# A graph layer and an expert layer on one core: first expert prepared in the last graph stage, second norm later in each stage, row data copied in the middle of a block

**Profiler page.** The page is one execution under the profiler, slowest core; times in us unless marked ns, Lnnn a source line. Parts: engine busy times, 40 slices in busy tenths (PEclk is TensorE's granted clock), DMA queues, the critical chain, the costliest instruction groups (busy, mean ns, idle before and its releaser), DMA issues. The chain is left out here.

```text
span 1177.4 us, 24685 instructions
## 1 busy us (share of the span) xinstructions
PE 1032.2 (88%) x8618; PEld 990.9 (84%) x8619; DVE 687.3 (58%) x1798; ACT 527.6 (45%) x1259; POOL 307.0 (26%) x342
## 2 busy tenths in 40 slices
PE   1635999999999999999999989972899999999997
PEld 1325899998989999899999989961899999999997
DVE  6987566656566665756666553123455555555554
ACT  4631344353433435344342523212466666665664
POOL 6130000202011020211202021021356565546633
PEclk9857899999999999999999999555899999999999
DMA  7431000101011010101101010005736672745712
GB/s 250 120 125 44 1 20 9 46 1 45 4 42 37 10 45 1 45 8 38 42 5 45 1 36 18 11 22 171 197 74 154 179 195 36 185 102 123 184 33 36
DMA packets 66316, 80.75 MB, mean 69 GB/s; under 512 B 9334, under 2 KB 57824, under 8 KB 66108
## 3 DMA queue, kind: packets, MB, share of 16 engines
q1 hardware_dynamic: 40924, 48.87, 13.8%
q0 software_dynamic: 25312, 30.80, 12.0%
HBM read 58.16 MB, written 22.37 MB: 68 GB/s over the span
## 5 line engine op out<-in xcount | busy, mean ns | idle before, releaser
L210 PE MATMUL bank<-hTh,w_ihh 128*128 128x250 f32 (+1 forms) x624 | 193.9, 311 | 4.4 <-DVE hTl L1549 4.3
L674 POOL DMA_INDIRECT rows_d<-rows,posu x50 | 64.4, 1288 | 458.7 <-DVE posu L1527 367.1
L212 PE MATMUL bank<-hTh,w_ihl 128*128 128x250 f32 (+1 forms) x624 | 180.8, 290 | 0.0
L211 PE MATMUL bank<-hTl,w_ihh 128*128 128x250 f32 (+1 forms) x624 | 180.6, 289 | 0.0
L2022 DVE TENSOR_TENSOR gTl<-bank,gTh 128x256 fp32r<-128x256 f32 x224 | 94.8, 423 | 139.5 <-ACT gTh L1884 133.4
L722 ACT ACTIVATE counts<-bank 128x450 f16<-128x450 f32 x175 | 95.7, 548 | 133.7 <-PE bank L882 127.7
L882 PE MATMUL bank<-oh_k,oh_a 125*128 125x225 f16 x1050 | 139.0, 270 | 16.8 <-DVE oh_k L1235 16.8
L892 PE MATMUL bank<-counts,xn 128*128 128x250 f16 (+1 forms) x1300 | 149.8, 268 | 2.3 <-issue 2.3
L1235 DVE TENSOR_TENSOR oh_k<-iota_row,k_tab 125x1356 f16<-125x1356 f16 x175 | 149.9, 856 | 0.0
L1878 ACT ACTIVATE bank<-bank,colsT 128x256 f32<-128x256 f32 x224 | 100.1, 447 | 102.0 <-PE bank L212 81.1
L210 PE MATMUL bank<-xTh,w1h 128*128 128x256 f32 x448 | 129.6, 289 | 10.9 <-POOLq L1793 4.5
(11 more groups left out here) (245 smaller groups left out, 2244.8 us busy)
## 6 DMA issues: line engine op xcount, KB each, us to landing
raw_e<-in_L_ffn_W SPq DMA_DIRECT2D x32, 512.0 KB, 6.5
x_blk<-rows_d SPq DMA_DIRECT2D x29, 260.0 KB
w1h<-in_L_ffn_W POOLq DMA_DIRECT2D x7, 1024.0 KB, 9.3
w2h<-in_L_ffn_W POOLq DMA_DIRECT2D x7, 1024.0 KB, 11.8
raw<-in_L_gnn_W_ih SPq DMA_DIRECT2D x6, 512.0 KB, 3.7
xn_row<-xn_d SPq DMA_DIRECT2D x12, 250.0 KB
x_row<-in_x SPq DMA_DIRECT2D x12, 250.0 KB
out<-x SPq DMA_DIRECT2D x12, 250.0 KB
```

Of the source, the lines that this page charges most:

```text
L210: nc.tensor.matmul(out, lh, rh, start=start, stop=False)
L211: nc.tensor.matmul(out, lh, rl, start=False, stop=False)
L212: return nc.tensor.matmul(out, ll, rh, start=False, stop=stop)
L674: pool.indirect_dma_start(out=rows_d, out_offset=bass.IndirectOffsetOnAxis(ap=posu[:, u, c:c + 1], axis=0), in_=rows[:, u, :], in_offset=N ...
```

**Old kernel.**

- time, median of 3: 1179.6 us (1178.98 to 1179.61)
- profiled execution: 1178.95 us, its span 1177.4 us
- busy share: TensorE, VectorE, ScalarE, GpSimd: 88%, 58%, 45%, 26%
- mean granted clock of TensorE: 0.937

**Computes.**

```python
xn  = layernorm(x)                                  # x: 3125 x 256
agg = segment_sum(xn[src], dst, 3125)               # 103125 edges
h   = relu(agg @ W_rel + b_rel + xn @ W_root)       # 512 wide
i, f, g, o = split(h @ W_ih.T + b_ih + b_hh, 4)
hl  = sigmoid(o) * tanh(sigmoid(i) * tanh(g))
x   = x + (hl @ W_fc + b_fc) + linear_attention(xn) # 8 heads of 32
t   = layernorm(x)                                  # input of the experts
top_p, top_idx = top_k(softmax(t @ Wr + br), 2)
xe  = layernorm(t) * ln_g[e] + ln_b[e]              # the second norm
y   = gelu(xe @ W1[e] + b1[e]) @ W2[e] + b2[e]      # 8 experts, 1024 wide
x   = x + sum over the two chosen experts of weight * y
```

**Modification.** Buffers of the first expert (`First`) are placed over tables that the graph part no longer reads after its last aggregation. In the last stage SyncE loads the first expert's weights and `b2`, ScalarE and VectorE split one quarter of the weights ahead of each gate group, and GpSimd fills the padding and small constants ahead of the last routing. VectorE builds the block tables right after the last positions, and SyncE stores the first padding, all ahead of the block boundary. In every stage the second of the two norms moves from ahead of the low part of `agg` to behind the low parts of `h`. In a block, `meta` of the next block is copied after the seventh of the eight low parts instead of at the block's end, with the row numbers kept in `row_f`.

```diff
@@ SyncE, last stage @@
+                else:
+                    sp.wait_ge(agg_ready, GROUPS)
+                    load_expert(sp, W1, W2, fe.raw, 0, keep.ld_raw_e[0])
+                    sp.dma_start(fe.b2_b[:, :], b2...broadcast_to(
+                        [P, EXPERTS * DIM])).then_inc(keep.ld_b2, 16)
...
             sp.wait_ge(st_x2[1], 16 * (GROUPS // 2) + 16)
+            sp.wait_ge(keep.tab_ready, 1)
+            sp.wait_ge(keep.moe_const, 1)
+            fill_end(sp, fe, rows_d, 0, keep.st_pad0)
@@ GpSimd, behind the stages @@
             each_stage(pool, stage)
+            pool.wait_ge(agg_ready, GROUPS)
+            last = Steps(pool, last_step)
+            g_.iota(fe.ecap[:, :], ...)
+            g_.iota(fe.steps[:, :], ...)
+            g_.iota(fe.numbers[:, :], ...)
+            last.did(g_.memset(fe.pad[:, :, :], 0.0))
+            last.settle()
+            g_.iota(fe.pad[:, :, DIM:DIM + 1], ...).then_inc(keep.moe_const, 1)
             route(None, GROUPS - 1, 0, TILES - FULL_GROUPS * TPG)
@@ ScalarE, gates(j) @@
+                    if not s.build_tiles:
+                        act.wait_ge(agg_ready, GROUPS)
+                        act.wait_ge(keep.ld_raw_e[0], 64)
+                        a_.activation(fe.weights(j)[0], fe.raw[:, j, :], ACT.Copy).then_inc(
+                            keep.w_hi0, 1)
...
             weights(GROUPS - 1, end.tiles)
+            a_.activation(fe.spare[:, :], ident[0:1, 0:1], ACT.Gelu)
@@ VectorE, a stage @@
                 if s.routes:
-                    normalise(r, 1 - s.parity, TPG, st)
+                    normalise(r, 1 - s.parity, TPG, st, 0)
                 late(s, 0)
                 dve.wait_ge(agg_hi, s.g + 1)
...
                     v_.tensor_tensor(hT[1][:, i, 0:n], h32[:, i % 2, 0:n], hT[0][:, i, 0:n],
                                      ALU.subtract).then_inc(h_lo, 1)
+                if s.routes:
+                    normalise(r, 1 - s.parity, TPG, st, 1)
 
                 def cell_out(j):
                     if j < HC - 1:
                         late(s, j + 1)
+                    if not s.build_tiles:
+                        dve.wait_ge(keep.w_hi0, j + 1)
+                        hi, lo = fe.weights(j)
+                        v_.tensor_tensor(lo, fe.raw[:, j, :], hi, ALU.subtract).then_inc(
+                            keep.w_lo, 1)
@@ VectorE, behind place() of the last nodes: the tables, moved from the expert part @@
+            dve.wait_ge(keep.moe_const, 1)
...
+            v_.tensor_copy(fe.tabi[:, :], tabf[:, :]).then_inc(keep.tab_ready, 1)
@@ expert part, SyncE @@
-            load_raw(0, 0)
-            sp.wait_ge(tab_ready, 1)
-            sp.wait_ge(moe_const, 1)
...
-            fill(0, st_pad0)
             sp.wait_ge(st_pad0, 16)
...
             load_block(0, 0)
             for e in range(1, EXPERTS):
-                fill(e, st_pad)
-            sp.dma_start(b2_b[:, :], ...).then_inc(ld_b2, 16)
+                fill_end(sp, fe, rows_d, e, st_pad)
@@ expert part, ScalarE @@
-            a_.activation(spare[:, :], ident[0:1, 0:1], ACT.Gelu)
-            act.wait_ge(ld_raw_e[0], 64)
-            for j in range(4):
-                if j == 2:
-                    act.wait_ge(tab_ready, 1)
-                    take_x(0)
-                    split_x(0)
-                a_.activation(first_weights(j)[0], raw[:, 0, j, :], ACT.Copy).then_inc(w_hi0, 1)
+            act.wait_ge(tab_ready, 1)
+            take_x(0)
+            split_x(0)
@@ expert part, VectorE, a block @@
+                        if m == MC // 2 + 2:
+                            take_meta(n + 1)
                         if m != MC // 2:
                             continue
                         dve.wait_ge(meta_taken, n + 1)
+                        st.did(v_.tensor_copy(row_f[:, :], meta[:, :, 0]))
...
-                    st.did(v_.tensor_copy(uid[:, :], meta[:, :, 0]))
+                    st.did(v_.tensor_copy(uid[:, :], row_f[:, :]))
...
-                    take_meta(n + 1)
```

More of the change, by code:

```diff
@@ L189, in program @@
                       for i in range(8)]
+        keep.tab_ready, keep.moe_const, keep.st_pad0, keep.ld_b2, keep.w_hi0, keep.w_lo = (
+            sem(n) for n in ("moe_tab", "moe_const", "st_pad0", "ld_b2", "w_hi0", "w_lo"))
+        keep.ld_raw_e = [sem(f"ld_raw_e{p}") for p in range(2)]
         gnn_phase(nc, sem, keep, xn_d, sums_d, rows_d, out, x, src, dst, W_rel, b_rel, W_root,
                   W_ih, b_ih, b_hh, W_fc, b_fc, kln_w, kln_b, vln_w, vln_b, Wr, br, ln_g, ln_b,
-                  b1)
+                  b1, W1, W2, b2)
         moe_phase(nc, sem, keep, rows_d, spare_d, W1, W2, b2, out)
@@ L203, in sbuf, with __init__, weights, load_expert @@
         return self.stack.enter_context(self.nc.sbuf_tensor(name, shape, dt))
+SUB = SLOTS // P
+LIST = MAXBLK + NODES // SLOTS + 2
+K_BLK, K_BASE, K_END, K_EXP = 0, EXPERTS, 2 * EXPERTS + 1, 3 * EXPERTS + 1
+MORE = NODES // SLOTS
+class First:
+    def __init__(self, m_, tag):
+        self.raw = m_.sbuf(tag + "raw_e0", [P, 4, RAW], F32)
+        self.w1 = [m_.sbuf(f"{tag}w1{q}0", [P, KC, FF], F32R) for q in "hl"]
+        self.w2 = [m_.sbuf(f"{tag}w2{q}0", [P, MC, DIM], F32R) for q in "hl"]
+        self.b2_b = m_.sbuf(tag + "b2_b", [P, EXPERTS * DIM], F32)
+        self.pad = m_.sbuf(tag + "pad", [P, SUB, ROW], F32)
+        self.ecap = m_.sbuf(tag + "ecap", [1, EXPERTS], F32)
+        self.steps = m_.sbuf(tag + "steps", [1, MORE], F32)
+        self.numbers = m_.sbuf(tag + "numbers", [1, LIST], F32)
+        self.tabf = m_.sbuf(tag + "tabf", [1, K_EXP + LIST], F32)
+        self.tabi = m_.sbuf(tag + "tabi", [1, K_EXP + LIST], I32)
+        self.spare = m_.sbuf(tag + "spare", [1, 1], F32)
+        self.over = m_.sbuf(tag + "over", [1, EXPERTS, MORE], F32)
+        self.past = m_.sbuf(tag + "past", [1, LIST, EXPERTS], F32)
+    def weights(self, j):
+        if j < 2:
+            return tuple(w[:, j, :] for w in self.w1)
+        return tuple(w[:, 4 * (j - 2):4 * (j - 1), :].rearrange("p m n -> p (m n)")
+                     for w in self.w2)
+def load_expert(eng, W1, W2, raw, e, signal):
+    for j in range(4):
+        if j < 2:
+            of = W1[bass.ds(e, 1), j * P:(j + 1) * P, :].rearrange("e p n -> p (e n)")
+            to = raw[:, j, :]
+        else:
+            r = (j - 2) * 4 * P
+            of = W2[bass.ds(e, 1), r:r + 4 * P, :].rearrange("e (m p) n -> p (e m) n", p=P)
+            to = raw[:, j, :].rearrange("p (m n) -> p m n", m=4)
+        eng.dma_start(to, of).then_inc(signal, 16)
+def fill_end(eng, first, rows_d, e, stored):
+    end = eng.value_load(first.tabi[0:1, K_END + e:K_END + e + 1], min_val=e * CAP,
+                         max_val=e * CAP + NODES)
+    eng.dma_start(rows_d[bass.ds(end, SLOTS), :].rearrange("(h p) f -> p h f", p=P),
+                  first.pad[:, :, :]).then_inc(stored, 16)
 def mm3(nc, out, lhs, rhs, start, stop):
@@ L215, in gnn_phase @@
 def gnn_phase(nc, sem, keep, xn_d, sums_d, rows_d, out, x, src, dst, W_rel, b_rel, W_root,
-              W_ih, b_ih, b_hh, W_fc, b_fc, kln_w, kln_b, vln_w, vln_b, Wr, br, ln_g, ln_b, b1):
+              W_ih, b_ih, b_hh, W_fc, b_fc, kln_w, kln_b, vln_w, vln_b, Wr, br, ln_g, ln_b, b1,
+              W1, W2, b2):
     ident, colsT, carry = keep.ident, keep.colsT, keep.carry
@@ L221, in gnn_phase @@
     with ExitStack() as ctx:
+        with ExitStack() as first:
+            fe = keep.first = First(Memory(nc, first), "e0_")
         m = Memory(nc, ctx)
+        xn16 = m.sbuf("xn16", [P, 2, SRC_BLOCKS, DIM], F16)
+        counts = m.sbuf("counts", [P, 2, SRC_BLOCKS, PADDED], F16)
+        a_tab = m.sbuf("a_tab", [PART, WINDOWS * PARTS, 2], F16)
+        k_tab = m.sbuf("k_tab", [PART, WINDOWS * PARTS, 2], F16)
+        oh_a = m.sbuf("oh_a", [PART, RING, SLICES, P], F16)
+        oh_k = m.sbuf("oh_k", [PART, RING, SLICES, KEYS + 1], F16)
         ones = m.sbuf("ones", [P, P], F32)
@@ L369, in gnn_phase @@
         end_ready, end_free = sem("end_ready"), sem("end_free")
+        last_step, tab_step = sem("last_step"), sem("tab_step")
         ok_counted, ok_summed, runs_ready, ld_all, span_ready, dst_step = (
@@ L535, in stage @@
                     load_rows(s.g + 1, 1 - s.parity, s.build_tiles)
+                else:
+                    sp.wait_ge(agg_ready, GROUPS)
+                    load_expert(sp, W1, W2, fe.raw, 0, keep.ld_raw_e[0])
+                    sp.dma_start(fe.b2_b[:, :], b2.rearrange("e n -> (e n)").unsqueeze(
+                        0).broadcast_to([P, EXPERTS * DIM])).then_inc(keep.ld_b2, 16)
                 sp.wait_ge(x2_ready, s.g + 1)
@@ L686, in _ @@
             each_stage(pool, stage)
+            pool.wait_ge(agg_ready, GROUPS)
+            last = Steps(pool, last_step)
+            g_.iota(fe.ecap[:, :], pattern=[[CAP, EXPERTS]], base=0, channel_multiplier=0,
+                    allow_small_or_imprecise_dtypes=True)
```

(130 more changed lines are left out.)

23 lines of the change are left out of this document (removed).

**Outcome.** Faster: a run takes 3.4% less time than it did.

| | before | after |
|---|---|---|
| time, median | 1179.6 us (1179.0 to 1181.7, 4 runs) | 1141.6 us (1133.9 to 1142.7, 4 runs) |
| profiled execution, its span | 1178.95 us, 1177.4 us | 1133.94 us, 1132.2 us |
| busy share: TensorE, VectorE, ScalarE, GpSimd | 88%, 58%, 45%, 26% | 89%, 62%, 47%, 27% |
| mean granted clock | 0.937 | 0.958 |

The ratio is 0.9661, with a 95% interval of 0.9617 to 0.9705. The four times of the changed kernel are 1133.9, 1141.5, 1141.8 and 1142.7 us, at mean granted clocks of 0.958, 0.949, 0.952 and 0.949: the execution that has a trace is the fast one of them, 7.7 us under the median.

A forecast was written before the change was run, and what follows sets the result against it. TensorE was taken to bound the stages and blocks, a serial chain the part between. Gains of 7 + 18 + 2 + 14 + 1.5 = 42.5 us gave about 1137 us, range 1125 to 1158.

The forecast's parts named there:

- Norm, all stages: Twelve stages: moving the second norm back gains 7 us of TensorE's 13.8 us wait for the low part of `agg`.
- a spell at half clock: Stages before the last: the earlier 3.1 us wait also cost a spell at half clock, near 2 us.
- Clock in the last stage: Last stage: without the 2.6 us wait, about 190 matmuls run at full clock, if it holds; taken as 18 us.
- its two cases: Last stage: clock holds (60%), 18 us gained, about 1137 us; or it fails to hold, about 1155 us.
- The rival at half array load: Last stage: half-loaded 126-column matmuls fail to hold 2.4 GHz, so about 1155 us; the held clock got 60%.
- Boundary: Graph part to experts: tables, first padding and weight split leave the path, first `x_blk` load 8.9 us earlier; net 14 us.
- 2 us of clock: First block: some 2 us at half clock behind the 4.5 us stop for `b2_b` go as well.
- Copy in mid-block: Expert blocks: an earlier `meta` lets row loads start half a block sooner, 1 to 2 us over the experts.

**Why the prediction was right, and which of its terms were mis-sized.**

The prediction was 1137 us, in a range of 1125 to 1158; the result is 1141.6 us, and the changed kernel run a second time took 1134.1. The main cause is the place of the second norm. Moved alone in the kernel before, it brought 1180.9 us to 1147.6; with all other parts of the change made and the norm left in its old place, the time was 1167.0 us. So 33 us come from the norm's place and 14 us from all the rest, measured against the 47 us that the changed kernel gained when it was run again; its first median gained 38.0. In the last stage alone the norm's place is worth 19.9 us (1154.0 against 1134.1 on the same chip).

That the total came so near is in part luck. In the traced execution, which gained 45.1 us where 42.5 were forecast, the stages gave 10.5 us more than their terms, the last stage's clock 4.5 less, the boundary 1.1 less and the blocks 1.9 less, and most of this cancelled. The median lies 7.7 us above that execution, and of such a spread the prediction says nothing.

**Norm, all stages: mis-sized.** The prediction counted 7 us of the 13.8 us that TensorE waited for the low part of `agg`, as it feared late one-hots (VectorE's input to the edge counts) and late cells (its part of the gates) behind the moved norm. The runs show no such price: TensorE waits 2.6 us for one-hots (2.7 before) and 4.2 us for the low parts of `h` (4.0 before), and the stages of 250 nodes come every 50.0 us instead of every 51.1. Up to the low part of `agg` in the last stage 19.5 us were gained. The prediction's 7 us, with 2 us for a spell at half clock, were about half of that. The 11 waits before the last stage sum to 11.3 us, one of them 3.1 and the other ten 0.8 on average; the period shrank by 1.1 us, so a little more than the wait itself went.

**Clock in the last stage: right in kind, between its two cases in size.** It said that the half clock follows that stage's wait of 2.6 us, that without the wait 126-column matmuls would start 0.11 us apart instead of 0.21, worth 18 us, and gave 60% to a clock that holds. With the norm put back in the last stage only, TensorE waits 3.08 us and the next matmuls are 0.21 us apart; without the wait the clock holds for 18 us of the stage in one execution and to its end in another. The stretch from the low part of `agg` to the positions shrank from 41.9 us to 28.4 and 26.3: 13.5 and 15.6 us, not 18. Two things make the difference. In the first execution the clock fell at 740.5 us, in the middle of busy matmuls. And at full clock TensorE no longer sets the end of this stretch alone. In the second execution the matmuls that rank the nodes within their experts end near 745.2 us, but the positions made from them wait for VectorE, which has the last quarter of the first expert's weights to split ahead of the last cell. VectorE in that execution:

```profile
744.17 1.22 DVE L1650 TENSOR_TENSOR e_w2l<-e_raw_e,e_w2h 128x1024 fp32r<-128x1024 f32 x1 [0.49 <-ACT e_w2h L877]
745.32 0.28 DVE L1656 TENSOR_TENSOR cell<-gate 128x125 f32<-128x125 f32 x1
745.97 0.29 DVE L1660 TENSOR_TENSOR h<-gate,cell 128x125 f32<-128x125 f32 x1 [0.37 <-ACT cell L887]
...
748.29 0.17 DVE L1617 CAST posu<-posf 125x4 uint32<-125x4 f32 x1
```

With the norm moved alone, and so without these splits, the same stretch took 24.6 us, 17.3 less than in the kernel before and near the forecast 18. So the splits cost about 1.7 us here. At half clock they cost little: with all of the change but the norm's place the stretch took 42.6 us against 41.9.

**The rival at half array load: neither shown nor refuted.** It said that 126-column matmuls would not hold 2.4 GHz. Of four traced executions without the wait and at this width, three lost the clock while TensorE was busy, 19 to 24 us behind the low part of `agg`, and one held it. Two of the three falls (740.5 and 743.4 us) stand amid 126-column matmuls; the third, at 746.2 us with the norm moved alone, came in the 256-column matmuls that follow them. At 250 columns the traced execution held it, and none of four took over 1136.4 us, while four of the changed kernel's eight took 1141.1 us or more. That fits the rival in a mild form, but one trace at 250 columns does not prove it. The small routing matmuls of 8 columns are another candidate: eight of them end 1.2 us ahead of the fall at 740.5 us. But the execution that held the clock has the same eight at 739.2 us, so they are not enough alone. The prediction took its rival from 40 us at half clock in the kernel before, with 190 matmuls; some 160 of these are 126 columns wide, up to 778 us, and the others are narrower or wider ones of the routing and the output. Why the changed kernel takes now 1133, now 1142 us also stays open in part: an earlier fall in this stage would do it, but both traces are of executions near 1133 us. The Trainium skill, "TensorE: Matmul & The Clock Gate", section "What's actually happening", says that "the default state is throttled, and activity releases the throttle" and ties the lower clock to idleness; the fall in or just behind the waits of 2.6 to 3.1 us agrees, though behind one of 2.5 us, with the norm put back in every stage, the clock stayed. The fall at 740.5 us, with TensorE busy 17.69 of the 18 us ahead of it, does not look like idleness, and there the measurement decides.

**Boundary: right.** It said 8.9 us from the earlier `x_blk` load, 4.5 us from a stop in the first block that waited for `b2_b`, 2 us of clock, less 1.2 us for GpSimd's padding ahead of the last routing: net 14 us. From the last positions to the `x_blk` load 8.6 us went, and from the load to the first `y` 5.5 (28.0 became 22.5), with no stop of 4.5 us left. So from the last positions to the first `y` 45.0 us became 31.0, and the last routing grew by 1.1 us, from 14.3 to 15.4: net 12.9 us. The padding is in the trace, between GpSimd's last scatter of the stage before and the norm that the routing waits for:

```profile
755.34 1.19 POOL L741 DMA_INDIRECT rows_d<-rows,posu  x1 [0.31 <-issue]
756.55 0.14 POOL L756 IOTA e_ecap<- 1x8 f32 x1
...
756.88 0.52 POOL L762 MEMSET e_pad<- 128x520 f32 x1
...
757.61 0.23 POOL L729 TENSOR_SCALAR rs<-mv 125x1 f32<-125x1 f32 x1
```

**Copy in mid-block: the wait went, the gain did not come.** It said 1 to 2 us over the experts. In the kernel before TensorE waited 1.8 us for row loads in the blocks behind the first `y`, and in the changed kernel such waits are gone, but for 0.6 us ahead of the first `y`. Yet the 28 blocks took 328.8 us before and 329.2 after. With the copy alone put back to the block's end, the changed kernel's blocks took 333.7 us, and TensorE waited 4.8 us for row loads, 1.1 of it ahead of the first `y`. So the copy saves 4.5 us there, and something that came with the early preparation takes as much. It shows in the waits, which with the copy in its old place are 4.8 us instead of 1.8, and in the block times: in the kernel before a block without a wait takes 11.7 us for every expert. In the changed kernel this holds for the experts with odd numbers; those with even numbers, whose weights lie in the new buffers over the graph part's memory, mostly take 12.0. Starts of `y` around such a block, first before, then after:

```profile
864.90 0.88 DVE L2045 TENSOR_SCALAR y<-bank,wsel 128x256 f32<-128x256 f32 x2
...
876.62 0.88 DVE L2045 TENSOR_SCALAR y<-bank,wsel 128x256 f32<-128x256 f32 x2
```

```profile
820.00 0.88 DVE L2081 TENSOR_SCALAR y<-bank,wsel 128x256 f32<-128x256 f32 x2
...
831.95 0.88 DVE L2081 TENSOR_SCALAR y<-bank,wsel 128x256 f32<-128x256 f32 x2
```

The matmuls of these experts are modelled at 283 ns instead of 281 and follow each other a little slower. The blocks are as slow with the norm put back and with the copy put back, and not with the norm moved alone, so they belong to the early preparation and its buffers. Whether the buffers' place is the cause was not tried.

**What to carry to other kernels.**

A short wait of the bounding engine ahead of a long stretch of work can cost many times its own length: here a wait of 3.1 us, put back in the last stage alone, cost 19.9 us, most of it as half clock behind it. So look at the granted clock behind each wait before sizing it by its length; a wait of 2.5 us in another stage left the clock alone. Work that is not needed in the stage (the second norm) belongs behind the value on which TensorE waits next, and the engine that does it had room there. Work moved under a slow stretch is free only as long as the stretch is slow: after the clock was back, the weight splits in the last stage cost about 1.7 us. The padding is another case: it stands in GpSimd's own order ahead of the last routing and cost about 1 us at either clock (the routing took 15.4 us with the norm put back too, and 14.3 with the norm moved alone).

**What was not expected of the hardware.**

- The granted clock fell from 1.00 to 0.50 with TensorE busy on 126-column matmuls and no wait ahead: at 740.5 us in one execution of the changed kernel and not at all in its last stage in another. With the norm moved alone it fell at 746.2 us, in the 256-column matmuls behind them.
- At half clock 40 us of uninterrupted matmuls (190 of them from 742 to 782 us in the kernel before, some 160 of them 126 columns wide) did not bring the clock back, while after the 3.1 us wait in the stage of 250 nodes it was back within 4 us.
- At full clock 250 columns cost hardly more than 126 in matmuls that each load their own weights: 0.117 us from start to start against 0.111.
- Blocks of the experts whose weights lie in other buffers took 12.0 us instead of 11.7, with the same matmuls and no wait.
